# Two-layer gated block on one core: the last stage's job plan, its banks, and the end of the first stage reordered

## The edit

- In the last stage the network jobs are dealt out to the steps by TensorE load: every step has a load from its fixed products and the jobs of the next batch, and jobs are added until it reaches the mean of what remains. They begin at step 3, and none of a batch before the third step after its gate.
- An `out` job becomes four parts of four matmuls each; between the parts stand the `hid` jobs of the next block. From the first part to the last the `out` job keeps one of the two banks, and every other job in that time goes through the other one.
- All jobs of a step stand ahead of `made_rows`.
- In the first stage the four mixes move from VectorE to GpSimd, and the loads for attention (bias table, scores' inputs) are issued after the loop of units, the latter behind the write of unit 62.

```diff
@@ -40,7 +40,7 @@
 M_FIRST, W_SLOTS, E_SLOTS = 4, 10, 40
 V_FIRST, V_MID = 18, 8
 DMA = 16
-FE, FFN_FROM = 8, 5
+FE, FFN_FROM = 8, 3
 MAGIC = 12582912.0
 TWO_PI_1 = 6.28125
 TWO_PI_2 = 0.00193500518798828125
@@ -367,18 +366,17 @@
                 if n == DIST_AT + 7:
                     sp.wait_ge(f_ready, 1)
                     sp.dma_start(K.fscr, dist).then_inc(f_wr, DMA)
-                if n == LOAD_SLOT:
-                    for s in range(6):
-                        sp.wait_ge(vb_wr[s], DMA * len(range(s, 2 * NW, 6)))
-                    for s in range(2):
-                        for k in range(4):
-                            load_table(sp, K, 0, s, k)
-                    for r in range(QR):
-                        sp.wait_ge(qk_wr[r], 4 * DMA * len(range(r, UNITS // 4, QR)))
-                    sp.wait_ge(h_ready, FT * NJOB)
-                    for s in range(2):
-                        load_scores_in(sp, K, 0, s)
+            for s in range(6):
+                sp.wait_ge(vb_wr[s], DMA * len(range(s, 2 * NW, 6)))
+            for s in range(2):
+                for k in range(4):
+                    load_table(sp, K, 0, s, k)
             write_unit(sp, UNITS - 2)
+            for r in range(QR):
+                sp.wait_ge(qk_wr[r], 4 * DMA * len(range(r, UNITS // 4, QR)))
+            sp.wait_ge(h_ready, FT * NJOB)
+            for s in range(2):
+                load_scores_in(sp, K, 0, s)
             for s in range(2):
                 sp.wait_ge(va_wr[s], DMA * len(range(s, NV, 2)))
 
@@ -453,6 +451,13 @@
                     g.tensor_tensor(bias_rows, mid_axis(b2r[:], BT), last_axis(K.coef_res[:, n], D), ALU.mult).then_inc(bias_added, 1)
                 else:
                     g.tensor_tensor(K.G0[:, n, :], K.G0[:, n, :], bias_rows, ALU.add).then_inc(bias_added, 1)
+
+            def mix(b):
+
+                n = slice(b * BT, b * BT + BT)
+                g.wait_ge(o_out, max(k for k in range(NJOB) if expert_of(k) is None and residual_of(k) * CT // BT == b) + 1)
+                g.wait_ge(moe_scaled, b + 1)
+                g.tensor_tensor(K.G0[:, n, :], K.G0[:, n, :], MOE[:, n, :], ALU.add).then_inc(mixed, 1)
 
             g.wait_ge(a_ready, B)
             g.wait_ge(idx_ready, 1)
@@ -485,8 +490,8 @@
                 if n >= GATHER_FROM:
                     for t in range((n - GATHER_FROM) * GATHER_EACH, min(NT, (n - GATHER_FROM + 1) * GATHER_EACH)):
                         gather(t)
-            for t in range((UNITS - GATHER_FROM) * GATHER_EACH, NT):
-                gather(t)
+                if n in MIX_AT:
+                    mix(MIX_AT.index(n))
 
         @block.vector
         def _(v):
@@ -609,10 +614,8 @@
                 v.wait_ge(turned, 2 * n + 2)
                 v.tensor_tensor(rq[r][:], both[:, ::-1, :], t1[s][:], ALU.add).then_inc(pair, 1)
 
-            def take_out(k, mixes):
-
-                if mixes:
-                    v.wait_ge(mixed, mixes)
+            def take_out(k):
+
                 v.wait_ge(o_ready, k + 1)
                 e = expert_of(k)
                 if e is None:
@@ -635,29 +638,17 @@
                 v.tensor_tensor(vw[u % 6][:, :, 1, :], by_head(bank(("v", u // 2, u % 2))), vw[u % 6][:, :, 0, :],
                                 ALU.subtract).then_inc(vb_lo, 1)
 
-            def mix(b, taken):
-                v.wait_ge(o_out, taken)
-                n = slice(b * BT, b * BT + BT)
-                v.wait_ge(moe_scaled, b + 1)
-                v.tensor_tensor(K.G0[:, n, :], K.G0[:, n, :], MOE[:, n, :], ALU.add).then_inc(mixed, 1)
-
             v.wait_ge(bp_in, 2 * DMA)
             ch.link(v.tensor_scalar(ba[:], ba[:], 0.01, None, ALU.max))
             v.tensor_scalar(bp[:], bp[:], 0.01, -1.0 / SCALE, ALU.max, ALU.mult).then_inc(ln_arg, 1)
             v.wait_ge(bias_in, 4 * DMA)
-            taken = mixes = 0
             for n in range(UNITS):
                 rope(n)
                 for kind, k, i in plan[n]:
                     if kind == "o" and i == FT - 1:
-                        take_out(k, mixes)
-                        taken = k + 1
+                        take_out(k)
                     elif kind == "v":
                         v_sub(2 * k + i)
-                for b in range(B):
-                    if n == MIX_AT[b] or n == UNITS - 1 < MIX_AT[b]:
-                        mix(b, taken)
-                        mixes = b + 1
             v.wait_ge(mixed, B)
             v.memset(K.SACC[:], 0.0)
 
@@ -1319,6 +1310,26 @@
 
 
 CHAINED = 3
+COST = {"turn": 5, "z": 9, "c1": 9, "k": 9, "c2": 9, "q": 9, "v": 9, "zt": 5, "hid": 11, "out": 9, "y": 9}
+MADE_F32, MADE_BF16, SHARE_COST = 19, 6, 18
+GATE_AT = [0] + [FE * (b - 1) + 4 for b in range(1, B)]
+ROUTED = [n + 3 for n in GATE_AT]
+
+
+def banks_of(jobs):
+
+    bank, before, last, nxt, held = {}, {}, [None, None], 0, None
+    for job in jobs:
+        if job[0] == "out" and job[2] > 0:
+            bank[job], last[held] = held, job
+            if job[2] == FT - 1:
+                held = None
+            continue
+        k = nxt if held is None else 1 - held
+        bank[job], before[job], last[k], nxt = k, last[k], job, 1 - k
+        if job[0] == "out":
+            held = k
+    return bank, before
 
 
 def stats1(v, ch, K, b):
@@ -1360,15 +1371,18 @@
     for j in range(NR):
         if j + 1 < NR:
             feed.append(("zt", j + 1, 0))
-        feed.append(("out", j, 0))
-        if j + 1 < NR:
-            feed += [("hid", j + 1, i) for i in range(FT)]
-    cost = {"zt": 1, "hid": 2, "out": 7}
-    total, done, span = sum(cost[job[0]] for job in feed), 0, FE * B - FFN_FROM
-    for job in feed:
-        at[FFN_FROM + done * span // total].append(job)
-        done += cost[job[0]]
-    at = [[job for job in jobs if job[0] != "out"] + [job for job in jobs if job[0] == "out"] for jobs in at]
+        for i in range(FT):
+            if j + 1 < NR:
+                feed.append(("hid", j + 1, i))
+            feed.append(("out", j, i))
+    load = [(MADE_F32 if n + 1 < FE else MADE_BF16) + SHARE_COST + sum(COST[job[0]] for job in at[n]) for n in range(FE * B)]
+    rest = sum(load) + sum(COST[job[0]] for job in feed)
+    for n in range(FE * B):
+        quota = rest / max(FE * B - 1 - n, 1)
+        while feed and (load[n] + COST[feed[0][0]] / 2 <= quota or n == FE * B - 1) and n >= ROUTED[feed[0][1] // 2]:
+            load[n] += COST[feed[0][0]]
+            at[n].append(feed.pop(0))
+        rest -= load[n]
     return [("turn", 0, 0), ("turn", 0, 1), ("c1", 0, 0), ("c1", 0, 1), ("k", 0, 0), ("k", 0, 1), ("c2", 0, 0), ("c2", 0, 1)], at
 
 
@@ -1416,14 +1430,14 @@
     place = {job: a for a, job in enumerate(jobs)}
     step_of = {job: n for n, step in enumerate(steps) for job in step}
     act_takes = [job for job in jobs if job[0] != "out"]
-    dve_takes = [job for job in jobs if job[0] in ("v", "zt", "out")]
+    dve_takes = [job for job in jobs if job[0] in ("v", "zt") or job[0] == "out" and job[2] == FT - 1]
     act_nth = {job: k + 1 for k, job in enumerate(act_takes)}
     dve_nth = {job: k + 1 for k, job in enumerate(dve_takes)}
-    GATE_AT = [0] + [FE * (b - 1) + 4 for b in range(1, B)]
-    SILU_AT = [step_of["out", 2 * b + 1, 0] + 1 for b in range(B)]
+    bank_of, before = banks_of(jobs)
+    SILU_AT = [step_of["out", 2 * b + 1, FT - 1] + 1 for b in range(B)]
 
     def bank(job):
-        return ax[place[job] % 2]
+        return ax[bank_of[job]]
 
     def half(c):
         return slice(c * CH, c * CH + CH)
@@ -1543,7 +1557,7 @@
                 elif kind == "zt":
                     v.wait_ge(by_act, act_nth[job])
                     v.tensor_tensor(ZT[low, half(b)], bank(job)[low, :], ZT[low, half(b)], ALU.subtract).then_inc(by_dve, 1)
-                elif kind == "out":
+                elif kind == "out" and c == FT - 1:
                     v.wait_ge(aux_made, place[job] + 1)
                     v.tensor_tensor(Y[:, 4 * b:4 * b + 4, :], bank(job)[:].rearrange("p (t d) -> p t d", d=D),
                                     mid_axis(wob[:], 4), ALU.add).then_inc(by_dve, 1)
@@ -1683,7 +1697,7 @@
                     ins = act.copy(ZT[:, half(b)], src[0:3 * ER, :])
                 else:
                     if b >= 2 and c == 0:
-                        act.wait_ge(aux_made, place["out", b - 2, 0] + 1)
+                        act.wait_ge(aux_made, place["out", b - 2, FT - 1] + 1)
                     ins = act.activation(hT[b % 2][:, c, :], src[:], ACT.Relu, bias=wib[:, c:c + 1])
                 ins.then_inc(by_act, 1)
 
@@ -1750,13 +1764,11 @@
 
             def aux(job):
                 kind, b, c = job
-                a, dst = place[job], bank(job)
-                if a >= 2:
-                    before = jobs[a - 2]
-                    if before in dve_nth:
-                        pe.wait_ge(by_dve, dve_nth[before])
-                    else:
-                        pe.wait_ge(by_act, act_nth[before])
```

(23 more changed lines are left out.)

## What the kernel has to compute

```python
def _L0_ffn_ref(x, ...):                       # first layer's g
    ...
    combine, dispatch = top1_gate(attn_out, wg, capacity)
    dispatched = jnp.einsum('sec,sm->ecm', dispatch, attn_out)
    h = gelu(jnp.einsum('ecm,emi->eci', dispatched, inter_w) + inter_b[:, None, :])
    expert_out = jnp.einsum('eci,eim->ecm', h, output_w) + output_b[:, None, :]
    moe_out = jnp.einsum('sec,ecm->sm', combine, expert_out)
    rh = gelu(attn_out @ res_inter_w + res_inter_b)
    res_mlp_out = rh @ res_output_w + res_output_b
    coef = jax.nn.softmax(attn_out @ res_coef, axis=-1)
    return res_mlp_out * coef[:, :1] + moe_out * coef[:, 1:] + residual

def _L1_attn_ref(x, ...):                      # second layer's s
    ...
    lc = sigmoid(jnp.tanh(x @ cs_w1.T + cs_b1) @ cs_w2.T + cs_b2)
    lam = jnp.clip(sigmoid(decay_params) * (1.0 + 0.2 * lc[..., None]), 0.0, 0.9995)
    def step(state, inp):
        qt, kt, vt, dt = inp
        state = state * dt[..., None] + kt[..., None] * vt[:, :, None, :]
        return (state, jnp.einsum('bhe,bhef->bhf', qt, state))
    _, ys = jax.lax.scan(step, init, xs)
    return y @ o_w.T

def _L1_ffn_ref(x, ...):                       # second layer's g
    top1 = jnp.argmax(softmax(x @ gate_W.T + gate_b), axis=-1)
    base = x @ wi_W.T + wi_b
    for i in range(8):
        lora = (x @ lora_A[i].T) @ lora_B[i].T
        expert_out = relu(base + lora) @ wo_W.T + wo_b
        out = out + (top1 == i)[..., None] * expert_out
    return out
```

## Where the time went without the edit

| | |
|---|---|
| median of three runs | 1714.51 us (1712.38 to 1714.52) |
| the profiled execution, its own time | 1715.64 us |
| its span | 1713.9 us |
| granted TensorE clock, mean | 0.975 |

### Its profile

How to read it: one execution, slowest core, us unless ns; L and a number is a source line. 1 busy time by engine, 2 the same in 40 slices (tenths; PEclk the granted TensorE clock), 3 DMA queues, 4 the chain that set the end, 5 groups by cost and what they waited for, 6 DMA issues and landing times. The chain is left out here.

```text
span 1713.9 us, 41072 instructions
## 1 busy us (share of the span) xinstructions
PE 1562.5 (91%) x12929; PEld 882.7 (51%) x13088; DVE 1453.5 (85%) x3110; ACT 1193.2 (70%) x1871; POOL 1340.1 (78%) x756
## 2 busy tenths in 40 slices
PE   5879999875999999999999999999999999889988
PEld 3435555332555555555555555555555555445666
DVE  8778978996898898988989889898898988576766
ACT  6536444545888888888888888888888888644431
POOL 6676846856999988998998998999999999443445
PEclk9899999987999999999999999999999999899999
DMA  5466866768999999999999999999999999300110
GB/s 171 137 179 189 222 162 170 199 173 211 192 195 232 192 196 223 205 193 224 202 192 220 208 186 224 205 194 216 205 198 202 236 195 168 94 19 4 28 32 25
DMA packets 735176, 296.52 MB, mean 173 GB/s; under 512 B 630192, under 2 KB 697778, under 8 KB 735104
## 3 DMA queue, kind: packets, MB, share of 16 engines
q1 hardware_dynamic: 732304, 292.17, 76.8%
q0 software_dynamic: 2048, 3.15, 1.1%
q10 hardware_dynamic: 768, 0.53, 0.1%
HBM read 101.34 MB, written 58.85 MB: 93 GB/s over the span
## 5 line engine op out<-in xcount | busy, mean ns | idle before, releaser
L1306 POOL TENSOR_TENSOR probs_lo<-probs 128x1024 bf16<-128x1024 f32 x512 | 956.2, 1893 | 99.1 <-ACT probs L1256 72.4
L1256 ACT ACTIVATE probs<-scores,neg_max 128x1024 f32<-128x1024 f32 x512 | 586.9, 1147 | 162.9 <-DVE neg_max L1169 158.8
L1169 DVE CUSTOM_DVE_ANT_0 scores<-score_ps,bias_tab 128x1024 f32<-128x1024 f32 x512 | 608.0, 1221 | 45.5 <-issue 41.7
L1075 PE MATMUL score_ps<-x 128*128 128x512 bf16 x865 | 274.4, 384 | 58.6 <-DVE neg_max L1169 26.5
L1114 PEld LDWEIGHTS turn_ps<-ident_bf,probs 128*128 128x128 bf16 x4096 | 250.8, 98 | 61.2 <-issue 1.4
L1114 PE MATMUL turn_ps<-ident_bf,probs 128*128 128x128 bf16 x4096 | 271.6, 220 | 0.0
L1133 PE MATMUL pv_ps<-probs_t_hi,v_hi_lo 128*64 128x512 bf16 x2048 | 257.6, 384 | 0.0
L1263 ACT COPY probs_t_hi<-turn_ps 128x1024 bf16<-128x1024 bf16 x256 | 253.6, 991 | 1.2 <-PE turn_ps L1114 1.2
L1080 PE MATMUL score_ps<-x 64*128 64x512 bf16 x1024 | 209.0, 383 | 0.0
L440 POOL TENSOR_TENSOR qk_parts<-rotated,qk_parts 128x1024 bf16<-128x1024 f32 x64 | 137.4, 2151 | 87.3 <-ACT qk_parts L873 87.0
L1185 DVE COPY probs_t_hi<-turn_ps 128x1024 bf16<-128x1024 bf16 x256 | 175.5, 686 | 2.4 <-PE turn_ps L1114 2.3
(11 more groups left out here) (237 smaller groups left out, 2205.0 us busy)
## 6 DMA issues: line engine op xcount, KB each, us to landing
x<-qk_parts SPq DMA_DIRECT2D x192, 256.0 KB, 3.3
qk_parts<-qk_parts SPq DMA_DIRECT2D x252, 128.0 KB, 2.6
v_hi_lo<-v_parts SPq DMA_DIRECT2D x64, 256.0 KB, 3.3
bias_tab<-bias_by_distance SPq DMA_DIRECT2D x64, 240.0 KB, 3.8
v_parts<-bias_tab SPq DMA_DIRECT2D x52, 256.0 KB, 3.1
probs_t_lo<-probs_lo SPq DMA_TRANSPOSE x512, 3.4
v_stacked<-v_three SPq DMA_DIRECT2D x72, 32.0 KB, 2.0
g<-in_x SPq DMA_DIRECT2D x4, 512.0 KB, 6.2
```

The source lines that it names most:

```text
L1075: pe.matmul(sp_[n % 2][:, cs], QB[s][:, q], KK[s][:, cs], start=True, stop=False)
L1169: v.tensor_tensor_reduce(SB[n % 2][:], sp_[n % 2][:], TB[s][:, j:j + S], -SCALE, 3.0e38, ALU.add, ALU.min, neg_max[:, n % 16:n % 16 + 1]). ...
L1256: act.activation(PR[n % NP][:], SB[n % 2][:], ACT.Exp, bias=neg_max[:, m:m + 1], scale=-1.0, accum_out=row_sum[:, m:m + 1]).then_inc(exped, 1)
L1306: g.tensor_tensor(LQ[n % NL][:], PR[n % NP][:], PRB[n % NP], ALU.subtract).then_inc(low_made, 1)
```

## Timing with the edit

New time over old: 1.0099, so slower.

| | before | changed |
|---|---|---|
| median (four runs each) | 1714.51 us (1712.38 to 1716.03) | 1730.05 us (1729.06 to 1731.69) |
| ratio, 95% interval | | 1.0099 (1.0084 to 1.0113) |
| span of the profiled execution | 1713.9 us | 1727.3 us |

What follows compares the result with a forecast made beforehand. The prediction took VectorE to bound the end of the first stage and TensorE the last stage. From 1714.5 us it took 4.1 for the mixes and 0.4 for the last stage (2 + 6.4 - 8): about 1710 us, range 1700 to 1720.

Steps and rivals of the forecast that it cites:

- The end of the first stage is bound by VectorE, and two of the four mixes count, 4.1 us: End of first stage: moving the last two mixes to GpSimd saves VectorE 2 x 2.07 = 4.1 us; the first two count nothing.
- The reordered loads move the handover by little: Handover from first stage to attention: the reordered loads should move it by little, since the same bytes still pass.
- TensorE's total work in the last stage stays: Last stage: TensorE is the bound and its total work stays, so only its holes can close.
- The late hole: Last stage, 1650 to 1670 us: the wait for the last batch's routing goes, 3.0 us idle plus 3.4 us clock, 6.4 us.
- The start of the network jobs: Last stage: jobs begin two steps earlier, the first still needing the first batch's routing; 2 us gained of 6.1 us idle.
- About 12 waits on the one bank: Last stage: while an output job holds one bank, other jobs wait for copies in the second, 0.66 us each, 8 us lost.
- The way to the other side: Last stage: one-bank waits last 1.5 us each, 18 us in all, and the clock falls; about 1720 us, slower given 0.20.

## Looking back

### Why the prediction was wrong

The forecast was 1710 us, 4.5 us faster; measured were 1730 us, 15.5 us slower. **The main cause is the output job (16 matmuls that end a block of the second layer's network) cut in four parts that holds one of the two banks.** With the new plan but whole output jobs and alternating banks, the kernel took 1707.59 us, 0.9957 of the time before; with the changed kernel's parts and held bank it took 1730.05 us, 1.0099. With the parts and the held bank but the old spreading it took 1737.95 us, 1.0134. The last stage was 226.5 us long with whole jobs, 251.6 us with parts under the old spreading, 244.4 us in the changed kernel and 224.6 us before. Cutting the job cost in two ways: other jobs waited for the one bank left (7.9 us more idle TensorE than with whole jobs), and nothing long stood between the expert transposes (`zt` jobs, which need the routing of the batch) and the matmuls that need them (8.0 us more).

- *The end of the first stage is bound by VectorE, and two of the four mixes count, 4.1 us.* The mechanism was right and the term too small: with the first stage's change alone the kernel took 1710.37 us, about 6 us less (ratio 0.9964, 0.9947 to 0.9980), and in the changed kernel attention began 6.8 us earlier. Where the first two mixes went GpSimd was busy 8.98 of 10 us, and I counted nothing for them. Yet with all four mixes on GpSimd, VectorE's last rotation started 9.7 us earlier in the changed kernel, more than the mixes' 8.3 us. The row read for the last two, GpSimd busy 1.28 of 10 us from 360 us, holds neither of them: VectorE ran them at 356.2 and 381.5 us, and from 350 to 360 us GpSimd was busy 7.35 of 10 us. So the count of two rested on a wrong row.
- *The reordered loads move the handover by little.* Of the 9.7 us by which the rotations ended earlier, 2.9 us were lost before the scores began, 2.4 to 3.9 us over seven traces with this first stage. The term was put at nothing. The order of the loads was not tested alone.
- *TensorE's total work in the last stage stays.* The matmuls did (1129 in both), their busy time did not: 210.7 us instead of 206.5, 4.2 us more, a term put at nothing. The mean granted clock of the stage is 0.97 in both.
- *The late hole, for the routing of the last batch, goes, 3.0 us and 3.4 us of clock.* It did: the 3.0 us wait is not in the changed trace, and the clock there is 1.00. But a hole of 5.7 us earlier in the stage brought the low clock back: 0.74 over 20 us.
- *The start of the network jobs gains 2 us.* It lost. The first expert transposes now waited 4.1 us for the routing, and a hidden job in step 7 waited 5.7 us for transposes in its own step, behind a late scan. I had looked for whether the routing was ready, and not for how long the copy and subtraction behind the transposes take when nothing stands in between. In all, waits of this kind went from 6.4 to 12.8 us, where I had them fall by 5.0 us, and by 8.4 us with their clock. **This is the step that failed outright**, and its sign was wrong. With whole output jobs under the same plan these waits were 4.8 us, as a run of 3.8 us of matmuls hid the rest. So most of this loss, too, came from cutting up the output jobs. Keeping the transposes one step away from their users, with the parts kept, removed these waits and brought back only about 3 us of the stage (1727.74 us), as other waits took their place.
- *About 12 waits on the one bank, 0.66 us each, 8 us.* The mechanism was right, the term too small. Waits on banks and copies went from 7.4 to 19.4 us, 12.0 us more. Leaving out three short ones that both kernels have, the changed kernel has 21 of them, 0.87 us on average, where the kernel before had 9 of 0.69 us. The length for a plain copy was right (0.68 us), but waits of 0.8 us behind a tanh, 1.5 us behind VectorE's subtraction and 1.6 us behind `lam` or `q` stood among them, and 4.5 us went to a wait I had not listed: the job after an output job was given the very bank that VectorE was still emptying. With the other bank for that job the kernel took 1726.18 us (ratio 1.0075), about 4 us less, with overlapping intervals.
- *The way to the other side: 1720 us with waits of 1.5 us and a falling clock, chance 0.20.* Its direction came true and its price did not: the waits were 0.87 us on average, the stage's clock stayed at 0.97, and the time was 10 us beyond it, as the waits for transposes and the longer busy time were not in it. How far the single bank alone can go was measured: with whole output jobs in one bank and all others in the other, and nothing cut, the kernel took 1787.23 us (ratio 1.0417) and the clock was 0.87 over the last stage. The waits could have been counted: in the changed plan 19 jobs directly follow, in their step, a job that uses the same bank, and in the plan before none do. At 0.66 us each that is an estimate of 12.5 us, near the 12.0 us measured.

Three things are not settled. Of TensorE's 4.2 us of additional busy time, some may be the alternation of output parts and hidden jobs (two matmuls of a hidden job take 0.91 or 1.01 us right after most parts in the chain of waits and 0.86 us elsewhere); no run parts this from the clock. The two ways in which the cut costs were told apart by the waits in the traces, not by a kernel that has parts and two free banks. And a kernel that keeps the parts but has all waits removed was not tried.

### What to carry to other kernels

With two banks, a long job is not only work but cover: while its matmuls run, the copies of its neighbours end. Cutting it up to fill holes takes a bank from everyone else and the cover from what follows; count each pair of neighbours that then share a bank, at the length of what empties it, before believing in the balance. Balancing TensorE's load per step gained nothing measurable here: with whole output jobs the kernel had a ratio of 0.9957 with the balanced plan and of 0.9964 with the old one. The holes that were left came from waits and not from uneven steps.

### What the runs showed of the hardware

- Idle time of TensorE can be paid for twice, and its sum does not tell how much. With 54.7 us of idle time in 295.8 us the mean clock was 0.87, and the same 1129 matmuls kept TensorE busy for 241.1 us instead of 208.6 us at 0.95. But the changed kernel's stage had 33.7 us of idle time in 244.4 us and a clock of 0.97, and the one with whole output jobs 17.9 us in 226.5 us and 0.95, with two holes of 3.8 and 4.7 us where the changed kernel had one of 5.7 us. Behind that one an output product took 3.78 us instead of 2.05 us.
- GpSimd took four 128x1024 additions of 2.4 us in a stretch where it had been busy up to 9.0 of 10 us, and VectorE, at 9.7 of 10 us and rid of them, ended its rotations 9.7 us earlier. A busy share of nine tenths on a second engine did not yet mean that it was the bound.
- Small VectorE operations beside a long GpSimd product took 2.27 and 2.49 us instead of 0.2 to 0.3 us, some 4.3 us of delay ahead of a 5.7 us hole on TensorE. In the kernel with whole output jobs four others took 5.09 us instead of 0.8 us ahead of a hole of 4.7 us.
